# One scope for the GRU and the attention projections, a query scale from a bound, and edge tables fetched ahead

## The chip, the core and the metric

The kernel runs on one core of a Trainium2 chip. The metric is the device time of one execution in microseconds (us). The kernel before took 2023.43 us (median of three runs, 2017.8 to 2029.15). A change of under about half a per cent, some 10 us, can't be told from no change here.

## The reference

A graph of N = 3125 nodes with 256 features and 53125 edges goes through four layers, each added to its input and normalised over the features. Cut to what matters:

```python
x = ln(x + relu(gcn(relu(gcn(x, W1, b1)), W2, b2)))        # layer 0: two aggregations
msg = h[src] + relvectors[edge_type]                       # layer 1: third aggregation, then a GRU cell
gi = segment_sum(msg, dst) @ w_ih.T + b_ih;  gh = h @ w_hh.T + b_hh
r, z = sigmoid(i_r + h_r), sigmoid(i_z + h_z);  n = tanh(i_n + r * h_n)
x = ln(x + (1 - z) * n + z * h)
x_norm = layernorm(x, ln_g, ln_b)                          # layer 2: attention over the edges
q, k, v = x_norm @ Wq.T + bq, x_norm @ Wk.T + bk, x_norm @ Wv.T + bv
dk, dv = silu(edge_attr @ Wdk.T + bdk), silu(edge_attr @ Wdv.T + bdv)
attn = silu(sum(q[dst] * k[src] * dk, axis=1)) * cutoff(edge_weight)
x = ln(x + segment_sum(v[src] * dv * attn, dst) @ Wo.T + bo)
x = ln(x + gcn(x, W) )                                     # layer 3: one aggregation
```

## The kernel before, in words

Nodes stand in 25 tiles of 128 rows (`NODE_TILES`), and five tiles make a round (`SLOTS`, `ROUNDS`). The program is a row of scopes; in each the five engines have an instruction stream of their own, written out by hand in program order, and wait for each other on semaphores. Where a scope ends all engines meet. Nothing else sets the order: no planner, only the order of the code and the waits. SP and POOL start the DMAs, so an SP queue is served in the order written.

First come scopes that build a dense 0/1 adjacency and a copy of it in main memory (`adj_copy`). `layers` then runs three aggregations, each as seven chunks of up to 512 columns: a chunk is 100 matmuls on TensorE (L1012; 25 tiles, two halves, two parts) and one with the biases (L1029). While the third runs, ACT (L1070) and DVE (L1196) split pieces of the edge attributes into a rounded float16 part and the rest, and SP stores them (L881). `STEPS` numbers the 21 chunks g; the third aggregation has g = 14 to 20, j = 0 to 6.

`PowerScale` finds a power of two for rounding. DVE leaves a peak per partition, TensorE spreads it over all partitions (`on_tensor`, L526, waits for `peaked`), DVE takes the largest and works out the power in six small operations (`on_vector`, L531 to L537).

`gru_update` (888 to 1056.5 us) takes one tile after another: a transpose (L1315), 16 matmuls (L1331 to L1342), DVE adds the biases (`take`, L1393 and L1395), and once a round is taken, `update` does the element-wise rest and the norm (L1401 to L736), with the first two takes of the next round in its gap. Its DVE first splits the edge weights (`split_dkv`, with a PowerScale of their measured peak); its loops over the rounds are loops of the hardware (`Fori`).

`attention_inputs` (1056.5 to 1155 us) normalises each tile with gain and shift (L1468 to L1473, a round ahead), transposes, multiplies (L1533, L1536), and DVE takes q (L1478) and k, v (L1480). POOL clears `total` first (L1556), makes the inverse root of each round's variances (L745), and stores k, v by rounds. After each round DVE finds q's peak (L1485); a PowerScale of it ends the scope.

`attention_edges` has two scopes. `split` (1155 to 1164.6 us) loads six tables and rounds q into float16 parts, five pieces on ACT (L1603) and five on DVE (L1611). `edge` runs 110 groups of four steps of 128 edges: SP loads the attributes (L1675, a ring of five groups) and the destinations (L1680, two groups), POOL gathers k, v rows (L1733, a ring of five groups), TensorE makes the edge terms (L1749 to L1751), picks q (L1764) and sums (L1777, L1783), ACT and DVE do the rest; a group's first product on DVE is its "pair" (L1887). A `Fori` body holds 50 groups. SP also brings the first block of `adj_copy` back in 25 pieces (L1697) into the room of q.

`ending` multiplies by Wo, norms, and does the last aggregation with `adj_copy` in seven blocks, four of them loaded at its start (L2001).

## Time and profile before

| what | value |
| --- | --- |
| profiled execution | 2023.18 us |
| its span, first to last instruction | 2021.5 us |
| mean granted TensorE clock | 0.887 |
| busy: PE, DVE, ACT, POOL | 1714.4 (85%), 1325.4 (66%), 848.5 (42%), 576.5 us (29%) |
| DMA | 278.95 MB, mean 138 GB/s |

The page's slices give each engine's busy share over the span; TensorE's row is full in most of it and has holes at the start, and where one scope follows another. Shares are means over stages with different limits, so the profile is read by stretches: in each, what the engine that ends last waited for. PE is TensorE, PEld its weight load, DVE VectorE, ACT ScalarE, POOL GpSimd, SP SyncE; a q behind a name is the engine's sequencer or queue. PEclk is the granted clock as a share of 2.4 GHz (0.50 is 1.2 GHz).

### The profile page before, as it was taken

How to read it: one execution, taken by the hardware profiler on the slowest of the kernel's cores; microseconds unless marked ns; L12 is line 12 of the kernel's file. 1: busy time of each engine (PE TensorE's matmuls, PEld its weight loads, DVE VectorE, ACT ScalarE, POOL GpSimd, SP SyncE). 2: the span in 40 equal slices, each digit the busy share in tenths (PEclk: the TensorE clock that was granted, in tenths of full speed). 3: DMA queues.
4: the chain of work that ended last, by engine and by line, in shares of the span. 5: the costliest groups of instructions: out<-in, count | busy, mean ns of one | idle time of the engine just before them, and what ended most of it. 6: DMA issues, size and time to landing. Idle time of an engine off the chain costs nothing. (4 is left out here: it accounts for less than half of the span.)

```text
span 2021.5 us, 39424 instructions
## 1 busy us (share of the span) xinstructions
PE 1714.4 (85%) x8963; PEld 1018.7 (50%) x8964; DVE 1325.4 (66%) x3164; ACT 848.5 (42%) x1616; POOL 576.5 (29%) x567
## 2 busy tenths in 40 slices
PE   4656666599999979959958679999979999998998
PEld 2434444244655534435535346666646666656555
DVE  8877777534434421125778759999969999987323
ACT  2056666300011211112221148888868888875100
POOL 1000000201101100000011077777767777741000
PEclk8555555799999989979988879999989999999999
DMA  3000000684434453452211278888868888848300
GB/s 97 0 5 0 0 0 0 238 295 140 140 92 126 124 172 107 124 170 59 75 44 52 90 230 241 237 238 240 239 198 238 239 234 240 239 145 260 103 21 24
DMA packets 231906, 278.95 MB, mean 138 GB/s; under 512 B 79882, under 2 KB 195260, under 8 KB 231726
## 3 DMA queue, kind: packets, MB, share of 16 engines
q1 hardware_dynamic: 190477, 134.89, 23.1%
q0 software_dynamic: 41264, 142.11, 22.7%
q8 instruction: 74, 1.21, 0.2%
q14 instruction: 91, 0.74, 0.1%
HBM read 225.47 MB, written 51.43 MB: 137 GB/s over the span
## 5 line engine op out<-in xcount | busy, mean ns | idle before, releaser
L1733 POOL DMA_INDIRECT edge_kv<-kv,edges_src_row x440 | 486.8, 1106 | 144.0 <-issue 135.0
L1810 ACT ACTIVATE edge_d_kv<-edge_ps_d,third_d_scale 128x512 f32<-128x512 f32 x440 | 264.7, 681 | 11.4 <-PE edge_ps_d L1751 10.2
L1012 PE MATMUL layers_sums<-first_adj 128*128 128x512 f16 (+2 forms) x1200 | 231.0, 354 | 0.0
L1783 PE MATMUL edge_ps_m<-edge_message,edge_hot 128*128 128x256 f32 x880 | 218.0, 391 | 7.4
L1895 DVE SCALAR_TENSOR_TENSOR edge_prod<-edge_prod,edge_d_kv 128x256 f32<-128x256 f32 x440 | 188.0, 431 | 42.3 <-ACT edge_d_kv L1810 0.7
L637 ACT ACTIVATE first_adj<-build_part 128x1200 f32 x136 | 159.1, 1170 | 103.1 <-PE build_part L671 72.1
L1749 PE MATMUL edge_ps_d<-third_w_high,edge_attr 128*128 128x512 f16 x440 | 169.1, 384 | 17.7 <-issue 10.7
L1012 PEld LDWEIGHTS layers_sums<-first_adj 128*128 128x128 f16 x1200 | 117.4, 98 | 114.3 <-issue 7.2
L1783 PEld LDWEIGHTS edge_ps_m<-edge_message,edge_hot 128*128 128x128 f32 x880 | 152.6, 190 | 38.8 <-issue 0.3
L1750 PE MATMUL edge_ps_d<-third_w_low,edge_attr 128*128 128x512 f16 x440 | 169.0, 384 | 0.0
L1751 PE MATMUL edge_ps_d<-third_bias_parts,third_bias_row 128*128 128x512 f16 x440 | 168.8, 384 | 0.0
L1887 DVE TENSOR_TENSOR edge_prod<-edge_ps_q,edge_kv 128x512 f32<-128x512 f32 x220 | 140.8, 681 | 25.7 <-PE edge_ps_q L1764 24.4
L671 PE MATMUL build_part<-build_col_hot,build_row_hot 128*128 128x200 f16 x816 | 151.8, 355 | 0.0
L1012 PE MATMUL layers_sums<-first_adj,layers_held 128*128 128x512 f16 (+2 forms) x700 | 140.2, 363 | 13.6 <-DVE layers_held L1079 13.6
L1826 ACT ACTIVATE edge_hot<-edge_spot_hot,edge_weight 128x128 f32<-128x128 f16 x440 | 139.2, 390 | 0.4 <-DVE edge_weight L1901 0.4
L1908 DVE TENSOR_TENSOR edge_message<-edge_kv,edge_d_kv 128x1024 f32<-128x1024 f32 x110 | 133.7, 1216 | 0.0
L1764 PE MATMUL edge_ps_q<-edges_q_parts,edge_pick 128*128 x880 | 114.1, 273 | 0.0
L1835 ACT ACTIVATE third_total<-edge_ps_m 128x768 f32 x110 | 89.2, 811 | 54.2 <-DVE third_total L1916 54.2
L1012 PEld LDWEIGHTS layers_sums<-first_adj,layers_held 128*128 128x128 f16 x700 | 69.4, 99 | 82.9 <-issue 18.9
L1196 DVE SCALAR_TENSOR_TENSOR first_tables<-first_tables,all_attr_scale 128x416 f16<-128x416 f32 x64 | 40.4, 650 | 106.5 <-ACT first_tables L1070 106.3
L665 PE MATMUL build_part<-build_zero 128*128 128x8 f16 x408 | 31.4, 171 | 92.7 <-ACT first_adj L637 72.0
L1764 PEld LDWEIGHTS edge_ps_q<-edges_q_parts,edge_pick 128*128 128x128 f16 x880 | 86.2, 98 | 34.1 <-issue 0.6
(339 smaller groups left out, 2505.3 us busy)
## 6 DMA issues: line engine op xcount, KB each, us to landing
adj_copy<-first_adj SPq DMA_DIRECT2D x5, 3200.0 KB
edge_dst_all<-dst_place SPq DMA_DIRECT2D x110, 128.0 KB
edge_attr<-attr_parts SPq DMA_DIRECT2D x440, 32.0 KB
first_tables<-attr_t POOLq DMA_DIRECT2D x32, 416.0 KB, 4.1
first_tables<-attr_t SPq DMA_DIRECT2D x64, 208.0 KB, 2.6
attr_parts<-first_tables SPq DMA_DIRECT2D x128, 104.0 KB, 2.5
ending_ring<-adj_copy SPq DMA_DIRECT2D x4, 3200.0 KB
edge_kv<-kv,edges_src_row POOLq DMA_INDIRECT x440
```

The source lines that it names most:

```text
L637: nc.scalar.activation(later.rearrange("p s (j w) -> p j s w", w=BUILD_W), part[:, m % 2, 2 * SLOT_COLS:].rearrange("p (j c) -> p j c", c= ...
L671: last = nc.tensor.matmul(to, row_hot[:, slot, k // 2, :, k % 2], col_hot[:, slot, k // 2, :, k % 2], start=first, stop=True, skip_group_c ...
L1012: last = nc.tensor.matmul(sums[:, g % 2, h, 0:width(c)], parts(p, s)[:, part * D + h * P:part * D + (h + 1) * P], matrix(p, c, s), start=( ...
L1733: nc.gpsimd.indirect_dma_start(kv[:, step % (RING * G), :], None, io["kv"], bass.IndirectOffsetOnAxis(ap=src_row[:, step:step + 1], axis=0 ...
L1749: nc.tensor.matmul(ps_d[:, k, :], attr[:, slot * G + k, :], w_high[:, :], start=True, stop=False)
L1750: nc.tensor.matmul(ps_d[:, k, :], attr[:, slot * G + k, :], w_low[:, :], start=False, stop=False)
L1751: nc.tensor.matmul(ps_d[:, k, :], bias_row[:, :], bias_parts[:, :], start=False, stop=True).then_inc(multiplied, 1)
L1764: last = nc.tensor.matmul(ps_q[:, k // 2, k % 2, :], pick[:, m % 2 * G + k, :], q_parts[:, bass.ds(at, 1), part, :].rearrange("p a f -> p ...
L1783: last = nc.tensor.matmul(to, hot[:, m % 2 * G + k, :], message[:, m % 2 * G + k, :], start=(k == 0), stop=True, skip_group_check=True)
L1810: nc.scalar.activation(d_kv[:, m % 2 * G + k, :], ps_d[:, k, :], ACT.Silu, scale=d_scale[:, 0:1]).then_inc(activated, 1)
L1887: nc.vector.tensor_tensor(prod[:, two:two + 2, :], ps_q[:, b, :, :], kv[:, slot * G + 2 * b:slot * G + 2 * b + 2, 0:D], ALU.mult).then_inc ...
L1895: nc.vector.scalar_tensor_tensor(prod[:, slot, :], prod[:, slot, :], 1.0, d_kv[:, slot, 0:D], ALU.mult, ALU.mult, accum_out=score[:, slot: ...
```

## The change

The GRU and the projections become one function, `dense`, in one scope, with the rounds written out instead of looped. DVE does the first round's attention norm ahead of the GRU's last `update`. The peak of q is no longer measured: its scale comes from a bound, made of the weights' and norms' peaks in the third aggregation (`scale_peaks`, ten operations on DVE after the splits of j = 4; two spreads on TensorE after half of chunk g = 19; twelve small operations after the splits of j = 5). The edge weights' scale is made there too. Each tile of q is rounded when it is taken (ACT `q_round`, DVE `q_rest`), and the scope `split` is gone. At the start of `dense` SP loads the first rows ahead of the weights, and at its end it loads the edge tables, the first destinations and the first attributes. k, v are stored from the buffers `gates` and `news`. The first block of `adj_copy` comes back at the start of `ending`, in five pieces.

TensorE's rows at the end of the third aggregation, first of before, then of the change (L1012 is L1019 there, L1029 is L1039):

```order
L1029 MATMUL layers_sums<-layers_w,layers_b 128x512 x2
L1012 MATMUL layers_sums<-first_adj 128x384 x100
L1029 MATMUL layers_sums<-layers_w,layers_b 128x384 x2
L1012 MATMUL layers_sums<-first_adj 128x256 x100
L1029 MATMUL layers_sums<-layers_w,layers_b 128x256 x2
```

```order
L1019 MATMUL layers_sums<-first_adj 128x384 x52
L526 MATMUL layers_turned<-all_ident,layers_w_peak 128x128
L526 MATMUL layers_turned<-all_ident,layers_q_peak 128x128
L1019 MATMUL layers_sums<-first_adj 128x384 x48
L1039 MATMUL layers_sums<-layers_w,layers_b 128x384 x2
```

The two spreads stand between the 52nd and the 53rd of 100 matmuls of the 384 wide chunk.

DVE's rows around the splits of j = 4, first of before, then of the change (`first_tables` rows are splits, `layers_staged` takes a chunk out of PSUM):

```order
L1196 SCALAR_TENSOR_TENSOR first_tables<-first_tables,all_attr_scale 128x416 x5
L1182 TENSOR_SCALAR layers_staged<-layers_sums 128x384
L1196 SCALAR_TENSOR_TENSOR first_tables<-first_tables,all_attr_scale 128x416 x4
L1182 TENSOR_SCALAR layers_staged<-layers_sums 128x256
L1196 SCALAR_TENSOR_TENSOR first_tables<-first_tables,all_attr_scale 128x416 x3
```

```order
L1226 SCALAR_TENSOR_TENSOR first_tables<-first_tables,all_attr_scale 128x416 x5
L1122 TENSOR_SCALAR layers_dkv_bias<-layers_dkv_bias,all_attr_scale 128x4
L1124 TENSOR_REDUCE layers_w_peak<-layers_y 128x1
L1125 TENSOR_REDUCE layers_row_peak<-layers_dkv_bias 128x1
L1126 TENSOR_TENSOR layers_w_peak<-layers_w_peak,layers_row_peak 128x1
L1128 TENSOR_REDUCE layers_gain_peak<-layers_y 128x1
L1129 TENSOR_REDUCE layers_shift_peak<-layers_y 128x1
L1130 TENSOR_REDUCE layers_row_peak<-layers_b 128x1
L1131 TENSOR_REDUCE layers_q_peak<-layers_w 128x1
L1132 SCALAR_TENSOR_TENSOR layers_gain_peak<-layers_gain_peak,layers_shift_peak 128x1
L1134 TENSOR_TENSOR layers_q_peak<-layers_q_peak,layers_gain_peak 128x1
L1135 SCALAR_TENSOR_TENSOR layers_q_peak<-layers_q_peak,layers_row_peak 128x1
```

The ten operations stand behind all five splits of j = 4 and ahead of the take of the 384 wide chunk.

DVE's rows where the attention norm of the first round starts, first of before, then of the change (`third_x` is the GRU's normed result):

```order
L726 TENSOR_SCALAR gru_spread<-gru_mean_var 128x5
L736 TENSOR_SCALAR third_x<-gru_y,gru_mean_var,gru_inverse 128x256 x5
L81 UNCONDITIONAL_BRANCH
L1457 UNCONDITIONAL_BRANCH
L1464 BN_STATS qkv_stats<-third_x 128x6 x5
L723 BN_AGGR qkv_mean_var<-qkv_stats 128x2 x5
L726 TENSOR_SCALAR qkv_spread<-qkv_mean_var 128x5
L1468 TENSOR_SCALAR qkv_y<-third_x,qkv_mean_var,qkv_inverse 128x256
```

```order
L739 TENSOR_SCALAR third_x<-dense_y,dense_mean_var,dense_inverse 128x256 x5
L1548 BN_STATS dense_q_stats<-third_x 128x6 x5
L726 BN_AGGR dense_q_mean_var<-dense_q_stats 128x2 x5
L729 TENSOR_SCALAR dense_q_spread<-dense_q_mean_var 128x5
L1553 TENSOR_SCALAR dense_q_y<-third_x,dense_q_mean_var,dense_q_inverse 128x256
L1556 TENSOR_TENSOR dense_q_y<-dense_q_y,dense_gain 128x256
L1558 TENSOR_TENSOR dense_q_y<-dense_q_y,dense_shift 128x256
```

Before, these rows stand behind the GRU's last norm and the crossing to the next scope (the two branches); now they stand behind the norm of the fourth round, ahead of the last `update`.

The diff, cut, and without lines of which only the indentation changes:

```diff
 def layers(nc, io, keep):
...
+        w_power = PowerScale(sc, keep["w_scale"][:, :], turned[:, 1, :], "w_")
+        q_power = PowerScale(sc, keep["q_scale"][:, :], turned[:, 2, :], "q_")
...
+                if j == 2:
...
+                    load_for_scales()
                 split_pieces(2, j)
...
+                    if s == 3 * TURN and g == 2 * CHUNKS_IN + 5:
+                        w_power.on_tensor(nc, pe, keep["ident"][:, :])
+                        q_power.on_tensor(nc, pe, keep["ident"][:, :])
...
+            def scale_peaks():
+
+                dve.wait_ge(scale_in, 16 * 7)
+                own(nc.vector.tensor_scalar(dkv_bias[:, :], dkv_bias[:, :], keep["attr_scale"][:, 0:1], 1.0 / BIAS_ROW,
+                                            ALU.mult, ALU.mult))
+                own(nc.vector.tensor_reduce(w_power.peak[:, :], y[:, 0:2, :], AX.XY, ALU.max, apply_absolute_value=True))
...
+                nc.vector.nop().then_inc(w_power.peaked, 1)
...
+                nc.vector.nop().then_inc(q_power.peaked, 1)
...
+                if p == 2 and j == 4:
+                    scale_peaks()
+                if p == 2 and j == 5:
+                    w_power.on_vector(nc, dve, own)
+                    q_power.on_vector(nc, dve, own)
...
-def gru_update(nc, io, keep):
+def dense(nc, io, keep):
...
+            load_rows(0, 0)
+            load_agg(0, 0)
+            load_rows(0, 1)
+            sp.dma_start(w_in[:, :, :], io["w_in"].rearrange("(h p) n -> p h n", p=P)).then_inc(w_loaded, 16)
+            load_agg(0, 1)
+            sp.dma_start(w_hid[:, :, :], io["w_hid"].rearrange("(h p) n -> p h n", p=P)).then_inc(w_loaded, 16)
...
+            for i in range(1, ROUNDS):
...
+                if i == 2:
+                    for name, one_row in (("src_row", False), ("column", True), ("packed", True), ("place", False),
+                                          ("cut", False), ("same", False)):
...
+            for n in range(EDGE_RING * GROUP_TILES):
+                sp.dma_start(keep["attr"][:, n, :], io["attr_parts"][:, bass.ds(at[n], P)]).then_inc(
+                    keep["attr_in"][n // GROUP_TILES], 16)
...
+            def q_round(n):
+                act.wait_ge(q_taken, n + 1)
+                nc.scalar.activation(q_parts[:, n, 0, :], q_now[:, n % SLOTS, :], ACT.Identity,
+                                     scale=keep["q_scale"][:, 0:1]).then_inc(q_high, 1)
...
+            q_copy(0)
+            q_copy(1)
             tanhs(ROUNDS - 1)
+            for n in range(2, NODE_TILES):
+                q_copy(n)
+                q_round(n - 2)
...
+            def q_rest(n):
+                dve.wait_ge(q_high, n + 1)
+                nc.vector.scalar_tensor_tensor(q_parts[:, n, 1, :], q_now[:, n % SLOTS, :], keep["q_scale"][:, 0:1],
+                                               q_parts[:, n, 0, :], ALU.mult, ALU.subtract).then_inc(q_low, 1)
...
+            for i in range(ROUNDS - 1):
...
+                if i == 1:
+                    split_dkv(dve, own)
+            dve.wait_ge(qkv_in, 64)
+            q_statistics(0)
...
+                q_normalise(0, k)
+            update(ROUNDS - 1)
+            for i in range(ROUNDS):
+                if i + 1 < ROUNDS:
+                    q_statistics(i + 1)
                 for k in range(SLOTS):
...
+                    q_take(i, k)
+                    if i + 1 < ROUNDS:
+                        dve.wait_ge(q_turned, i * SLOTS + k + 1)
+                        q_normalise(i + 1, k)
+                    n = i * SLOTS + k
+                    if n >= 3:
+                        q_rest(n - 3)
...
-        with Scope(nc, "split") as sc:
...
-                load_dst(0, 0)
-                load_dst(1, 1)
...
-                for m in range(RING):
-                    load_attr(m, at[m * G:m * G + G])
...
-                            if m in (1, 6):
-                                bring_back(i * 2 + m // RING)
...
+            for i in range(GROUPS):
+                tiles = slice(i * SLOTS, (i + 1) * SLOTS)
+                sp.dma_start(ring[0][:, tiles, :], io["adj_copy"][:, tiles, columns(0)]).then_inc(first_in[i], 16)
             for c in range(1, RING):
                 bring_back(c)
...
+                    if s % SLOTS == 0:
+                        pe.wait_ge(first_in[s // SLOTS], 16)
```

## Rows read from the trace of the kernel before

**Rows 1.** Busy time by stretch: us, engines busy (xcount), PEclk, DMA share, GB/s

```profile
1172.00:1815.00 643.00, 612.84 (x3181) 378.08 (x3181) 568.30 (x1646) 503.09 (x1096) 481.70 (x436) 0.98 0.79 231
```

**Rows 2.** Timeline, third aggregation: start, us, engine, line, operation, out<-in, count, [idle<-releaser]

```profile
845.68 16.43 PE L1012 MATMUL layers_sums<-first_adj 128*128 128x384 f16 x100
...
857.10 0.65 DVE L1196 SCALAR_TENSOR_TENSOR first_tables<-first_tables,all_attr_scale 128x416 f16<-128x416 f32 x1 [2.53 <-ACT first_tables L1070]
```

**Rows 3.** Timeline, the scale of the edge weights at the start of the GRU

```profile
892.83 0.69 DVE L1256 TENSOR_REDUCE gru_peak<-gru_dkv 128x1 f32<-128x512 f32 x1
...
894.52 0.80 PE L526 MATMUL gru_turned_ps<-all_ident,gru_peak 128*128 128x128 f32 x2 [16.98 <-DVEq L1259]
...
895.68 0.15 DVE L532 TENSOR_SCALAR gru_top<-gru_top 128x1 f32<-128x1 f32 x1
```

**Rows 4.** Timeline and busy time by stretch, after an idle stretch of TensorE

```profile
746.09 3.75 PE L1029 MATMUL layers_sums<-layers_w,layers_b 16*128 16x512 f32 x4 [7.25 <-DMA layers_w<-rel_counts]
...
746.00:748.00 2.00, 1.91 (x3) 0.90 (x4) 0.00 (x0) 0.00 (x0) 0.00 (x0) 0.50 0.04 8
...
752.00:754.00 2.00, 2.00 (x9) 0.82 (x8) 0.24 (x1) 0.00 (x0) 0.00 (x0) 0.78 0.94 296
```

**Rows 5.** Timeline and DMA issues (KB each, us to landing), start of the GRU

```profile
888.21 0.53 SPq L1274 DMA_DIRECT2D gru_dkv<-w_dkv  x1
...
900.93 2.00 PE L1331 MATMUL gru_ps<-gru_w_in,gru_agg 128*128 128x512 f32 x2
...
gru_w_hid<-w_hid SPq DMA_DIRECT2D x1, 768.0 KB, 6.0
```

**Rows 6.** Timeline, end of the GRU and start of the projections

```profile
1034.73 0.69 DVE L1393 TENSOR_TENSOR gru_gates<-gru_ps,gru_gate_bias 128x512 f32<-128x512 f32 x1 [1.72 <-PE gru_ps L1342]
...
1039.89 0.69 DVE L1393 TENSOR_TENSOR gru_gates<-gru_ps,gru_gate_bias 128x512 f32<-128x512 f32 x1 [3.87 <-PE gru_ps L1342]
...
1041.21 1.77 DVE L1401 TENSOR_TENSOR gru_news<-gru_news,gru_gates 128x256 f32<-128x256 f32 x5
...
1057.50 6.07 POOL L1556 MEMSET third_total<- 128x7168 f32 x1 [2.70 <-POOLq L84]
...
1064.95 0.41 DVE L1468 TENSOR_SCALAR qkv_y<-third_x,qkv_mean_var,qkv_inverse 128x256 f32<-128x256 f32 x1 [1.35 <-POOL qkv_inverse L745]
...
1071.17 1.72 DVE L1464 BATCH_NORM_STATS2 qkv_stats<-third_x 128x6 f32 x5
```

**Rows 7.** Timeline, end of the projections and the split stage

```profile
1135.30 1.48 DVE L1485 TENSOR_REDUCE qkv_peaks<-third_q  x1
...
1146.54 0.68 DVE L1480 TENSOR_TENSOR qkv_result<-qkv_ps,dense_b_qkv 128x512 f32<-128x512 f32 x1
...
1155.17 6.37 ACT L1603 ACTIVATE edges_q_parts<-third_q,all_q_scale 128x1280 f16<-128x1280 f32 x5 [13.75 <-PEq L84]
...
1156.57 7.40 DVE L1611 SCALAR_TENSOR_TENSOR edges_q_parts<-third_q,all_q_scale,edges_q_parts 128x1280 f16<-128x1280 f32 x5 [5.45 <-ACT edges_q_parts L1603]
```

**Rows 8.** Timeline, start of the edge loop

```profile
1164.64 0.82 SPq L1680 DMA_DIRECT2D edge_dst_all<-dst_place  x2
...
1172.02 0.58 PE L1749 MATMUL edge_ps_d<-third_w_high,edge_attr 128*128 128x512 f16 x1 [5.96 <-DMA edge_attr<-attr_parts]
...
1177.33 1.29 DVE L1887 TENSOR_TENSOR edge_prod<-edge_ps_q,edge_kv 128x512 f32<-128x512 f32 x2 [8.43 <-PE edge_ps_q L1764]
...
1211.34 1.28 DVE L1887 TENSOR_TENSOR edge_prod<-edge_ps_q,edge_kv 128x512 f32<-128x512 f32 x2
```

**Rows 9.** Timeline and costliest groups (busy, mean ns): gathers, and pairs at the loop boundary

```profile
1193.52 1.25 POOL L1733 DMA_INDIRECT edge_kv<-kv,edges_src_row  x1 [0.30 <-issue]
...
L1733 POOL DMA_INDIRECT edge_kv<-kv,edges_src_row x440 | 486.8, 1106 | 144.0 <-issue 135.0
...
1465.12 1.28 DVE L1887 TENSOR_TENSOR edge_prod<-edge_ps_q,edge_kv 128x512 f32<-128x512 f32 x2
...
1483.97 1.29 DVE L1887 TENSOR_TENSOR edge_prod<-edge_ps_q,edge_kv 128x512 f32<-128x512 f32 x2 [12.95 <-PE edge_ps_q L1764]
```

More of the change, by code:

```diff
@@ new lines, in _ @@
+            at = nc.values_load_multi_w_load_instructions(
+                keep["column"][0:1, 0:EDGE_RING * GROUP_TILES], engines=[mybir.EngineType.SP], min_val=0,
+                max_val=EDGES_P - P, skip_runtime_bounds_check_because="the chip counted these tiles itself")[1]
+            for m in range(2):
+                row = io["dst_place"].rearrange("t e -> (t e)")[m * GROUP_TILES * P:(m + 1) * GROUP_TILES * P]
+                sp.dma_start(keep["dst_all"][:, m * GROUP_TILES:(m + 1) * GROUP_TILES, :].rearrange("p k e -> p (k e)"),
+                             row.partition_broadcast(P)).then_inc(keep["dst_in"][m], 16)
@@ L1381, in _ @@
             dve.sem_inc(ready, SLOTS)
-            split_dkv(dve, own)
-            dve.wait_ge(consts, 64)
+            dve.wait_ge(biases, 32)
             own(nc.vector.tensor_tensor(gate_bias[:, 0:2 * D], b_in[:, 0:2 * D], b_hid[:, 0:2 * D], ALU.add))
@@ L1554, in _ @@
+            for n in range(NODE_TILES - 3, NODE_TILES):
+                q_rest(n)
         @block.gpsimd
@@ L1567, in attention_edges @@
     LOOPS = -(-GROUPS // BODY)
-    RING = 5
+    RING = EDGE_RING
     LAST = (LOOPS - 1) * BODY
```

1022 lines of the change are left out of this document (493 added, 529 removed).

## The prediction

> **What bounds the kernel now.** I read three views. The first is the table of busy time by stretch. In the edge loop, 1172 to 1815 us, TensorE is busy 612.84 of 643 us, DVE 568.30 and POOL 481.70, at a clock of 0.98 [rows 1]. This stage is a ring of engines near their limit, and the change takes no work out of it but 25 transfers. The second view is the timeline where one scope follows another: there TensorE has nothing to do, and what ends the hole is a chain of DMA, DVE and crossing. The third is the timeline of the third aggregation, where TensorE runs without a gap: whatever it is made to wait for there is lost. So the change shortens the holes and puts a wait into a full stretch, and each is priced by itself.
>
> **A. The bound in the third aggregation: +10.8 us.** The 384 wide chunk runs from 845.68 for 16.43 us [rows 2]. The two spreads stand after 52 of its 100 matmuls, so TensorE arrives at 845.68 + 0.52 x 16.43 = 854.2. The peaks come from DVE, which first finishes its five splits: the last begins at 857.10 and takes 0.65 [rows 2]. It waits for its data (idle 2.53 on ACT, itself behind SP's transfers), so it can't come sooner. Then ten operations: a reduction over 512 elements takes 0.69, a small one 0.15 [rows 3]. Two of 512, three of 256 (estimate 0.4, between 0.15 and 0.69) and five small ones, with about 0.04 between them, make 1.4 + 1.2 + 0.75 + 0.4 = 3.8. The second peak is there at 861.6, its spread (two passes, 0.80 [rows 3]) ends near 862.4. TensorE has stood still 8.2 us. Everything behind it (the take on DVE and ACT, further splits, SP's stores, the crossing) hangs on this chunk, so the 8.2 pass on in full. Then the clock: after 7.25 us without work, TensorE came back at 0.50, that is 1.2 GHz, and the stretch from 752 to 754 still shows 0.78 [rows 4], so from 746.1 until about 752.9 it ran at half speed: 6.8 us, 3.4 of them lost. Of these I count 2.6, since the spreads are in the 8.2. A shorter hole would keep the clock: the bounds are +8 and +13. The twelve small operations behind j = 5, some 2.3 us at 0.15 to 0.3 each, lie where DVE waits for the last chunk on TensorE; cover gone, they would cost just that. SP's seven added loads go out two chunks before their use.
>
> **B. The start of the GRU: -3.2 us.** SP's first load starts at 888.21, the first matmul with weights at 900.93: 12.7 us [rows 5]. In between stood four loads and a PowerScale for the edge weights, then the GRU's weights, then the rows. The second weight took 6.0 us to land [rows 5]. Now it is the sixth load. At some 0.5 us per issue (0.53 [rows 5]) it goes out at +3, lands at +9, and the first matmul comes at +9.5. The biases land later, but DVE needs them only for the first take. `split_dkv` moves behind the second `update` on DVE, 4.7 us of work against pauses of 3.87 and 1.72 per round [rows 6]. Bounds 0 (the weights land no sooner, queued behind more rows) and -5.
>
> **C. The end of the GRU and the projections: -9.3 us.** DVE now does ten us of attention norm before the last `update`: statistics 1.72 and about 1.9 with POOL's root, then 6.22 from 1064.95 to 1071.17 for five tiles [rows 6], 9.9 in all. Its pauses there, 1.72 and 3.87 [rows 6], take 5.6. So `update`, at 1041.21 [rows 6], starts 4.3 later, at 1045.5. Up to the next scope, whose first row is at 1057.50, it took 16.3 [rows 6]; about 1.0 was the crossing, so it ends at 1060.8. There the second round's statistics start, which before started at 1071.17 [rows 6]: -10.4. What went is the crossing, the first norm, and POOL's 6.07 us of clearing [rows 6], now done where POOL has no other work. After it each round loses the peak, 1.48 [rows 7], and gains five `q_rest`. A rest of 1280 elements takes 7.40/5 = 1.48 [rows 7], one of 416 takes 0.65 [rows 2]. So 256 cost 0.30 by the one and 0.40 by the other; I take 0.42 with the gap. Four rounds: 4 x (2.1 - 1.5) = +2.4; in the fifth DVE has pauses and only the peak counts, -1.3. Sum -10.4 + 1.1 = -9.3, bounds -6 and -12.
>
> **D. The split stage: -9.5 us.** The last take ends at 1146.54 + 0.68 = 1147.22, ACT's rounding starts at 1155.17 and the edge scope's first load is at 1164.64 [rows 7, 8]. The 8 us up to 1155.17 (the last store of k, v, its landing, the crossing) stay; they also cover the last three `q_rest`. The 9.5 behind go, with SP's six table loads. Bounds -8 and -10.
>
> **E. The start of the edges: -8 us.** The first pair came at 1177.33, 12.7 after the scope's first load, the sixth at 1211.34, 46.7 after [rows 8]. TensorE waited 5.96 us for attributes [rows 8]; these, and the destinations on which DVE later waited, are now there. TensorE would start at about +1.4 and need the 5.3 us from 1172.02 to 1177.33 [rows 8], a little more at half clock: first pair +6.7 to +8.7. The gathers are next: a gather takes 1.106 and 135.0/440 = 0.31 between, 5.65 per group [rows 9]. The sixth group's first gather went out at 1193.52 [rows 9], +28.9; its four are out at +34.2, and the sixth pair can come when they have landed. No row shows that time; between 0 and the 6.0 of a large weight [rows 5] I take 2, so +36.2 instead of +46.7: -10.5. But the loop from there on took (1465.12 - 1211.34)/45 = 5.64 per group [rows 8, 9], as slow as the gathers themselves. The lead they had, some ten us, is what E spends. I take -8, near the lower bound of -10.5, as the row of the gathers says so; the other bound is 0.
>
> **F, G.** The 25 transfers gone from the edge loop: -0.5, between 0 and -3. Their data now loads at the start of `ending`, where several stages of arithmetic come before the first sum: 0; if its cover were gone, some us.
>
> **Sum.** 10.8 - 3.2 - 9.3 - 9.5 - 8 - 0.5 = -19.7. The profiled execution took 2023.18, the median is 2023.43, so both give 2003.5.
>
> **The rivals.** First, TensorE doesn't stall: the peaks are ready by 854.2, or the hole is too short for the clock. Then A is 0 and the time 2003.5 - 10.8 = 1992.7. For it speaks only that the splits depend on transfers, which could come earlier; against it, that they would have to be 7 us earlier. 10%.
>
> Second, E comes to nothing: DVE's products settle at the same distance behind the gathers as before, or the gathers set the pace of the first groups. For it speaks that both run at 5.64 and 5.65 per group; against it, that the lead of ten us was not used by anything. E between 0 and -2: about 2010.5. 18%.
>
> Third, on the slower side: the gathers become the bound and get slower. A gather is not of constant length: one took 1.25 where the mean is 1.106 [rows 9]. If, without a lead, DVE's work always lies on the gathers and each takes 1.25, a group takes 4 x (1.25 + 0.31) = 6.24, 0.6 more than now, and the 50 groups up to the loop's boundary lose 30 us. There TensorE stands still anyway (from 1465.12 to 1483.97 [rows 9]) and the gathers get their lead back. 2003.5 + 30 = 2033. It decides from a mean of about 1.18, where it eats 15 us, so most of the gain. Against it: the first gathers of before, without DVE beside them, were not much faster than the later ones. The Trainium skill has a rule that speaks for this case: "DMA: Bandwidth & Descriptors", on software against hardware descriptor generation, says that GpSimd writes the descriptors into SBUF and is locked out of it while DVE works in its two-port mode. By that rule the stretch depends on which DVE instruction lies beside a gather. The trace agrees in so far as the length varies from 1.25 down to below the mean. 8%.
>
> That the change doesn't do what it says would be the first of the ACT copies, placed ahead of the last tanh, holding the last `update`: 2 us more, inside the range.
>
> **How the numbers follow.** The forecast of 2003.5 has 64%, with a range of its own from 1996 to 2011. Half a per cent, 10 us, is what can be told from no change; faster means below 2013.3. The forecast gives 0.60 of faster and 0.04 of same, the first rival 0.10 of faster, the second 0.12 of faster and 0.06 of same, the third 0.02 of same and 0.06 of slower. Together 0.82, 0.12, 0.06. The range of 8 in 10 reaches to the first rival below, 1992, and past the second above, 2015.
>
> **What would show it.** A: two L526 rows between 854 and 863 with an idle time of some 8 us ahead, released by DVE, and PEclk 0.50 behind. B: the first matmul with weights 9 to 10 us after SP's first load of the stage. C: the second round's attention statistics right behind the last norm, rounds of near 17 us. D: no rows of 1280 elements; the edge scope 8 us after the last take. E: the sixth pair 36 to 39 us after the scope's start, and no wait for attributes. The forecast is wrong if gathers are waited for group after group, if the weights land later than +12, or if the stall passes the end of the splits by more than 5 us.

## The result and the profile after

The changed kernel takes 1999.66 us (median of four runs, 1996.59 to 2006.58), the kernel before 2024.74 (four runs, 2017.8 to 2029.15): a ratio of 0.9896, with a 95% interval from 0.9868 to 0.9923. The forecast of 2003.5 is 3.8 us off; some of the steps behind it are further off than that. The profiled executions took 1997.52 us (span 1995.7) and 2023.18 (span 2021.5), so 25.8 us of span are to be found.

Both timelines are cut at the same events, and the stretches between them compared:

| stretch | before | after | change | forecast |
| --- | --- | --- | --- | --- |
| start to the first matmul of the 384 wide chunk | 845.68 | 841.30 | -4.4 | 0 |
| A: to the first load of the next scope | 42.53 | 53.44 | +10.9 | +10.8 |
| B: to the first matmul with weights | 12.72 | 8.39 | -4.3 | -3.2 |
| C: to the second round's attention statistics | 170.24 | 157.97 | -12.3 | -10.4 |
| C: to the end of the last take | 76.05 | 73.48 | -2.6 | +1.1 |
| D: to the first load of the edge scope | 17.43 | 7.92 | -9.5 | -9.5 |
| E: to the last of the 110 pairs | 645.6 | 640.3 | -5.3 | -8 |
| F and the rest, to the end | 211.3 | 212.9 | +1.6 | -0.5 |

The first row is no gain: of the edits only SP's seven loads lie in it, and in the ten other profiles (the kernel before and the variants below) the chunk starts between 845.1 and 851.0, with those loads or without. It is scatter of the profiled execution. From the chunk on the change is -21.4 against a forecast of -19.7.

**A.** TensorE and DVE around the two spreads (timeline after: start, us, engine, line, operation, out<-in, count, [idle<-releaser]), then busy time by stretch with the granted clock, the third number from the right:

```profile
841.30 8.62 PE L1019 MATMUL layers_sums<-first_adj 128*128 128x384 f16 x52
...
852.54 0.65 DVE L1226 SCALAR_TENSOR_TENSOR first_tables<-first_tables,all_attr_scale 128x416 f16<-128x416 f32 x1 [2.27 <-ACT first_tables L1080]
...
854.55 0.79 PE L526 MATMUL layers_turned<-all_ident,layers_w_peak 128*128 128x128 f32 x2 [4.63 <-DVEq L1127]
...
857.05 0.16 DVE L1135 SCALAR_TENSOR_TENSOR layers_q_peak<-layers_q_peak,layers_row_peak 128x1 f32<-128x1 f32 x1
...
857.32 0.80 PE L526 MATMUL layers_turned<-all_ident,layers_q_peak 128*128 128x128 f32 x2 [1.98 <-DVEq L1137]
857.91 9.52 PE L1019 MATMUL layers_sums<-first_adj 128*128 128x384 f16 x48
...
882.97 1.10 PE L1039 MATMUL layers_sums<-layers_w,layers_b 16*128 16x256 f32 x4 [3.03 <-DMA layers_w<-rel_counts]
```

```profile
851.00:853.00 2.00, 0.00 (x0) 0.00 (x0) 0.46 (x1) 0.64 (x1) 0.00 (x0) 1.00 0.74 212
...
859.00:861.00 2.00, 2.00 (x8) 0.94 (x7) 0.00 (x0) 0.00 (x0) 0.00 (x0) 0.50 0.03 8
861.00:863.00 2.00, 2.00 (x14) 1.18 (x12) 0.00 (x0) 0.00 (x0) 0.00 (x0) 0.98 0.00 0
```

The chunk's second half begins 7.99 us after the first has ended (849.92 to 857.91), for just the reason given: the peaks come behind the last split. DVE's small operations run until 857.21, and the spreads are the last link. The clock, still at 1.00 from 851 to 853, is at 0.50 until about 861, and 48 matmuls take 9.52 instead of the 7.9 that they have at full speed (0.48 of the 16.43 in [rows 2]). The last row is the end of the aggregation: its bias matmuls wait 3.03 us for `rel_counts`, where it was 1.84 before.

**B.** Start of `dense`:

```profile
894.74 0.33 SPq L1316 DMA_DIRECT2D dense_x_in_rows<-x  x1
...
897.08 0.47 SPq L1326 DMA_DIRECT2D dense_w_hid<-w_hid  x1
...
903.13 2.90 PE L1396 MATMUL dense_ps<-dense_w_in,dense_agg 128*128 128x512 f32 x3 [4.34 <-DMA dense_w_hid<-w_hid]
```

The second weight is the sixth load, goes out at +2.3 and ends TensorE's wait at +8.4; in [rows 5] the matmul came at +12.7. Its landing takes 5.9 us, about as long as before (6.0).

**C.** DVE, TensorE and POOL from the fourth round's norm to the first rounded tile:

```profile
1030.77 1.69 DVE L739 TENSOR_SCALAR third_x<-dense_y,dense_mean_var,dense_inverse 128x256 f32<-128x256 f32 x5
1032.38 1.72 DVE L1548 BATCH_NORM_STATS2 dense_q_stats<-third_x 128x6 f32<-128x256 f32 x5
...
1045.86 1.77 DVE L1526 TENSOR_TENSOR dense_news<-dense_news,dense_gates 128x256 f32<-128x256 f32 x5
1046.31 2.05 PE L1434 MATMUL dense_ps<-dense_w_qkv,dense_q_x_t 128*128 128x256 f32 x4 [4.77 <-ACT dense_q_x_t L1476]
...
1061.10 1.72 DVE L1548 BATCH_NORM_STATS2 dense_q_stats<-third_x 128x6 f32<-128x256 f32 x5
...
1073.35 0.48 DVE L1573 SCALAR_TENSOR_TENSOR third_q_parts<-dense_q_now,all_q_scale,third_q_parts 128x256 f16<-128x256 f32 x1
```

From the norm to the last `update` there are 15.09 us here, 11.10 before (1030.11 to 1041.21 in the trace, the end in [rows 6]): the insert costs 4.0 of its 9.9 us. From that `update` to the next statistics there are 15.24 us instead of 29.96. The other lines are told with the experiments and below.

**D and E.** From the last take into the edge loop: TensorE, the gathers on POOL, and the pairs (the first, the sixth, the 51st, and the one behind the loop's boundary):

```profile
1133.90 0.68 DVE L1568 TENSOR_TENSOR dense_gates<-dense_ps,dense_b_qkv 128x512 f32<-128x512 f32 x1
...
1142.50 0.39 SPq L1712 DMA_DIRECT2D third_w_out<-w_out  x1
...
1143.52 1.16 POOL L1736 DMA_INDIRECT edge_kv<-kv,edges_src_row  x1 [0.71 <-issue]
1143.69 0.63 PE L1752 MATMUL edge_ps_d<-third_w_high,edges_attr 128*128 128x512 f16 x1
...
1147.65 1.01 POOL L1736 DMA_INDIRECT edge_kv<-kv,edges_src_row  x1 [0.30 <-issue]
...
1151.83 1.29 DVE L1890 TENSOR_TENSOR edge_prod<-edge_ps_q,edge_kv 128x512 f32<-128x512 f32 x2 [7.39 <-DMA edge_kv<-kv,edges_src_row]
...
1180.35 1.28 DVE L1890 TENSOR_TENSOR edge_prod<-edge_ps_q,edge_kv 128x512 f32<-128x512 f32 x2
...
1438.04 1.29 DVE L1890 TENSOR_TENSOR edge_prod<-edge_ps_q,edge_kv 128x512 f32<-128x512 f32 x2 [0.35 <-DMA edge_kv<-kv,edges_src_row]
1455.87 1.29 DVE L1890 TENSOR_TENSOR edge_prod<-edge_ps_q,edge_kv 128x512 f32<-128x512 f32 x2 [12.56 <-PE edge_ps_q L1767]
```

The split stage is gone: 7.92 us from the last take's end to the first load. TensorE works on attributes at +1.2, no wait for them is left. But the first pair, at +9.3, waits for its gather, and pairs go on to: these are DVE's waits in the loop (us in total, times, longest), of after and then of before, and the group of the gathers on the page of after (busy, mean ns, idle before):

```profile
DVE edge_prod L1890 <- DMA edge_kv<-kv,edges_src_row: 32.5, 36, 7.4
DVE edge_prod L1890 <- PE edge_ps_q L1767: 16.0, 8, 12.6
```

```profile
DVE edge_prod L1887 <- PE edge_ps_q L1764: 24.4, 6, 12.9
```

```profile
L1736 POOL DMA_INDIRECT edge_kv<-kv,edges_src_row x440 | 493.5, 1122 | 134.5 <-issue 133.6
```

Before, no pair waited for a gather; after, 36 do. The sixth pair is at +37.9 where it was at +46.7 [rows 8], 8.8 earlier. The 51st is at +295.5 where it was at +300.5 [rows 8, 9]: 3.9 of the 8.8 are given back, at 5.73 us per group ((1438.04 - 1180.35)/45) instead of 5.64.

### The profile page after: what moved, and what is told of

Its sections match the earlier page's. It is cut to its first block and busy times, and to the rows that moved or that the text cites. A ratio compares the mean times of both kernels' runs of the same rounds, so it can differ in the third digit from the quotient of the medians.

```text
span 1995.7 us, 38865 instructions
## 1 busy us (share of the span) xinstructions
PE 1720.3 (86%) x8963; PEld 1017.1 (51%) x8964; DVE 1308.0 (66%) x3186; ACT 844.4 (42%) x1629; POOL 584.3 (29%) x567
## 5 line engine op out<-in xcount | busy, mean ns | idle before, releaser
L1736 POOL DMA_INDIRECT edge_kv<-kv,edges_src_row x440 | 493.5, 1122 | 134.5 <-issue 133.6
L1019 PE MATMUL layers_sums<-first_adj 128*128 128x512 f16 (+2 forms) x1200 | 232.7, 356 | 0.0
L1898 DVE SCALAR_TENSOR_TENSOR edge_prod<-edge_prod,edge_d_kv 128x256 f32<-128x256 f32 x440 | 179.8, 426 | 29.4 <-ACT edge_d_kv L1813 0.5
L1752 PE MATMUL edge_ps_d<-third_w_high,edges_attr 128*128 128x512 f16 x440 | 168.9, 384 | 11.4 <-issue 10.3
L1019 PEld LDWEIGHTS layers_sums<-first_adj 128*128 128x128 f16 x1200 | 118.0, 99 | 115.2 <-issue 8.5
L1890 DVE TENSOR_TENSOR edge_prod<-edge_ps_q,edge_kv 128x512 f32<-128x512 f32 x220 | 141.2, 683 | 49.1 <-DMA edge_kv<-kv,edges_src_row 32.5
L1786 PEld LDWEIGHTS edge_ps_m<-edge_message,edge_hot 128*128 128x128 f32 x880 | 147.9, 190 | 44.2 <-issue 2.5
L1753 PE MATMUL edge_ps_d<-third_w_low,edges_attr 128*128 128x512 f16 x440 | 168.7, 383 | 0.0
L1019 PE MATMUL layers_sums<-first_adj,layers_held 128*128 128x512 f16 (+2 forms) x700 | 139.7, 362 | 9.9 <-DVE layers_held L1089 9.9
L1911 DVE TENSOR_TENSOR edge_message<-edge_kv,edge_d_kv 128x1024 f32<-128x1024 f32 x110 | 133.6, 1215 | 0.0
L1767 PE MATMUL edge_ps_q<-third_q_parts,edge_pick 128*128 x880 | 114.9, 273 | 2.0 <-DVE edge_prod L1890 1.9
L1019 PEld LDWEIGHTS layers_sums<-first_adj,layers_held 128*128 128x128 f16 x700 | 69.3, 99 | 78.9 <-issue 14.7
L1767 PEld LDWEIGHTS edge_ps_q<-third_q_parts,edge_pick 128*128 128x128 f16 x880 | 86.1, 98 | 36.7 <-issue 3.5
```

The costliest lines, as they stand in the source:

```text
L1019: last = nc.tensor.matmul(sums[:, g % 2, h, 0:width(c)], parts(p, s)[:, part * D + h * P:part * D + (h + 1) * P], matrix(p, c, s), start=( ...
L1736: nc.gpsimd.indirect_dma_start(kv[:, step % (RING * G), :], None, io["kv"], bass.IndirectOffsetOnAxis(ap=src_row[:, step:step + 1], axis=0 ...
L1752: nc.tensor.matmul(ps_d[:, k, :], attr[:, slot * G + k, :], w_high[:, :], start=True, stop=False)
L1753: nc.tensor.matmul(ps_d[:, k, :], attr[:, slot * G + k, :], w_low[:, :], start=False, stop=False)
L1767: last = nc.tensor.matmul(ps_q[:, k // 2, k % 2, :], pick[:, m % 2 * G + k, :], q_parts[:, bass.ds(at, 1), part, :].rearrange("p a f -> p ...
L1786: last = nc.tensor.matmul(to, hot[:, m % 2 * G + k, :], message[:, m % 2 * G + k, :], start=(k == 0), stop=True, skip_group_check=True)
```

## The experiments

**e1: the spreads one chunk later.** They go into the last chunk, of 256 columns.

```diff
-                    if s == 3 * TURN and g == 2 * CHUNKS_IN + 5:
+                    if s == 3 * TURN and g == 2 * CHUNKS_IN + 6:
```

> Changed kernel, but TensorE's two spreads of the peaks stand half way through the last chunk of the third aggregation (256 wide) instead of the one before. Theory: the peaks are ready long before TensorE gets there, so neither spread waits, the clock stays at 1.0, the 384 wide chunk takes 16.4 us again instead of 26.1 and the stage ends 42.5 us after that chunk's start instead of 53.4; the time falls by 9 to 11 us against the changed kernel, to about 1989. Rival: the stall was hidden behind DVE's splits and SP's stores, which end the stage anyway; then the idle time moves to another wait and the gain is under 3 us.

TensorE's timeline:

```profile
847.50 16.43 PE L1019 MATMUL layers_sums<-first_adj 128*128 128x384 f16 x100
...
871.06 0.39 PE L526 MATMUL layers_turned<-all_ident,layers_w_peak 128*128 128x128 f32 x2
871.28 0.39 PE L526 MATMUL layers_turned<-all_ident,layers_q_peak 128*128 128x128 f32 x2
```

Neither spread waits, the chunk is back at 16.4 us, and the stretch A is 42.6 (42.53 before). 1991.75 us (five runs), ratio 0.9832 [0.9812, 0.9852], an interval wholly below that of the change (0.9868 to 0.9923); the medians differ by 7.9 us. So the stall was a cost of the place, and all of A can be had back by one number in the code: this version beats both kernels. Its profiled execution, the slowest of the five, shows nothing of that in the sum: A is 10.8 shorter in it, but the chunk starts 6.2 later than in the change, `dense` takes 1.7 longer, for which no run shows a cause, and the edge loop 3.0 (51st pair at +298.3).

**e2: the spreads later in the same chunk**, after 84 of 100 matmuls.

```diff
-                    if s == 3 * TURN and g == 2 * CHUNKS_IN + 5:
+                    if s == 5 * TURN and g == 2 * CHUNKS_IN + 5:
```

> Changed kernel, but the two spreads stand after 84 of the 100 matmuls of the 384 wide chunk instead of after 52. Theory that the clock's part comes from the length of the hole: TensorE arrives 13.8 us into the chunk, waits 0 to 2 us instead of 6.6, the clock stays full, and the chunk takes 18 to 19 us. Rival: any wait there costs the clock too, and the chunk takes over 21 us.

TensorE's timeline, and busy time by stretch:

```profile
859.24 0.38 PE L526 MATMUL layers_turned<-all_ident,layers_w_peak 128*128 128x128 f32 x2
861.62 0.73 PE L526 MATMUL layers_turned<-all_ident,layers_q_peak 128*128 128x128 f32 x2 [2.00 <-DVEq L1137]
862.15 4.24 PE L1019 MATMUL layers_sums<-first_adj 128*128 128x384 f16 x16
```

```profile
862.00:864.00 2.00, 2.00 (x8) 0.99 (x8) 0.00 (x0) 0.00 (x0) 0.00 (x0) 0.50 0.00 0
```

The hole shrinks to one of 2.00 us, as the peaks' time says, but the clock falls behind it as well: 0.50 from 862 to 864, and 16 matmuls take 4.24 us instead of 2.6. The chunk lasts 20.8 us, between what the two theories gave, and the stretch A 47.1. One run, 1995.07 us. The length of a hole alone does not decide, either: behind the 3.03 us at the end of the aggregation (A above) the clock stayed at 1.00 in the change, and the four matmuls took 1.10 us as they did before.

**e6: the peaks ahead of the splits.** DVE makes the peaks before the five splits of j = 4.

```diff
+                if p == 2 and j == 4:
+                    scale_peaks()
...
-                if p == 2 and j == 4:
-                    scale_peaks()
```

> Changed kernel, but DVE makes the peaks ahead of the splits of j = 4 instead of behind them; TensorE's spreads stay after 52 of 100 matmuls. Theory: the peaks are ready some 5 us after the chunk starts, TensorE comes 8.6 us after it and doesn't wait; the chunk takes 16.4 to 17 us and the stage ends 42.5 to 43.5 us after the chunk's start (53.4 in the changed kernel). Rival: the splits, pushed back by 4 us, delay SP's stores and the end of the stage; then it ends 46 us or more after the chunk's start.

TensorE's timeline:

```profile
854.29 7.96 PE L1019 MATMUL layers_sums<-first_adj 128*128 128x384 f16 x48
865.56 2.89 PE L1039 MATMUL layers_sums<-layers_w,layers_b 16*128 16x384 f32 x4 [3.31 <-DMA layers_w<-rel_counts]
```

The spreads wait no more, but the splits start later, SP's queue stores them in order and issues the load of `rel_counts` behind them (18.1 us into the chunk, 13.8 in the change), and TensorE waits 3.31 us for that at the chunk's end. Then the clock is at 0.50 again. The stretch A is 47.8: the rival's side, and 5 us above e1. More than half of the stall that was mended on DVE stayed away, the rest came back through SP's queue. 2001.51 us, one run.

**e3: no fetch ahead.** The first destinations and attributes are loaded at the start of the edge scope; everything else is as in the change. Ahead of the dots the end of `dense` on SP, behind them the start of the edge scope:

```diff
...
-                sp.dma_start(keep["attr"][:, n, :], io["attr_parts"][:, bass.ds(at[n], P)]).then_inc(
-                    keep["attr_in"][n // GROUP_TILES], 16)
...
+            load_dst(0, 0)
+            load_dst(1, 1)
+            at = columns(0, RING)
+            for m in range(RING):
+                load_attr(m, at[m * G:m * G + G])
```

> Changed kernel, but the first two destinations and the first 20 attribute tiles are loaded at the start of the edge scope again, as before. Theory (the gain at the start is partly given back, since without a lead the gathers set the pace): first pair near +12.7 us from the scope's start, sixth near +46.7, then 5.64 us per group, the pair at the loop's end near +300 instead of +295.6; time 5 us above the changed kernel. Rival as I predicted: the whole shift of 8.8 us at the sixth pair lasts, time 8 to 9 us above. Second rival: no difference over 2 us.

First pair at +13.5, sixth at +47.8, 51st at +301.5, last at +647.1 (after: +9.3, +37.9, +295.5, +640.3), at 5.64 us per group, and gathers 11.7 us ahead of the 51st pair as before. So the fetch ahead gives 9.9 us at the sixth pair and 6.7 by the end; the theory held in sign and nearly in size. 2010.42 us (five runs), 0.9928 [0.9901, 0.9955]: the interval overlaps that of the change, and the difference of the medians, 10.8 us, is larger than the stretch explains. What it holds beyond 6.7 is scatter or lies elsewhere; the trace gives the 6.7.

**e5: three gathers for four.** From the sixth group on the fourth gather of each group is left out (those rows keep what lay there), and DVE waits for three; the rest is unchanged.

```diff
-                for k in range(G):
+                for k in range(G if g < RING else G - 1):
```

> Changed kernel; from the sixth group of edges on POOL gathers k, v rows for three of the four steps only (the fourth step reads rows left from an earlier group, so its products are left as they fall). Theory that the gathers set the pace of the first 50 groups: POOL then needs 4.3 us a group, DVE no longer waits for a gather, the groups fall back to 5.6 us and the pair at the loop's end (the 51st) comes at +288 to +291 from the scope's start instead of +295.6. Rival: the pace of 5.73 comes from the ring of the other engines; then it stays at +294 or later.

The waits of POOL, and of DVE, in the loop:

```profile
POOL edge_kv L1736 <- DVE edge_message L1911: 187.5, 91, 16.3
```

```profile
DVE edge_prod L1890 <- DMA edge_kv<-kv,edges_src_row: 10.3, 4, 7.5
```

POOL now waits for DVE to free the ring, and DVE waits for a gather four times, all in the first groups. From the sixth to the 51st pair a group takes 5.64 us; the 51st is at +292.2, not as early as expected. So the gathers are the slower party in the change, by 0.09 us per group, and the other engines alone do 5.64, not 5.6.

**e8 and e9: the gathers' start.** The lead could be restored by gathers that go out sooner. e8 is e1 with the clearing of `zero` moved from POOL to DVE; e9 also lets the first five groups' gathers go without waiting for DVE's opening signal.

```diff
...
-            nc.gpsimd.memset(zero[:, :], 0.0).then_inc(set_up, 1)
             for g in range(GROUPS):
-                pool.wait_ge(messaged, g + 1)
-                pool.sem_inc(tick, 1)
+                if g >= RING:
+                    pool.wait_ge(messaged, g + 1)
+                    pool.sem_inc(tick, 1)
...
+            nc.vector.memset(zero[:, :], 0.0).then_inc(set_up, 1)
```

> The kernel with the spreads in the last chunk, and in the edge scope DVE clears the zero tile instead of POOL, so that POOL's first instruction there is a gather. Theory that the gathers set the pace at the start: the first gather starts 0.6 to 0.8 us earlier against the scope's start and the sixth pair comes that much earlier (near +37.3); at the loop's end as much is left. Rival: TensorE or DVE set the sixth pair; it stays at +38.0.

> As the run before it (spreads in the last chunk, DVE clears the zero tile), and POOL's first five groups of gathers no longer wait for DVE's opening signal, since their slots are empty. Theory that the gathers set the pace at the start: the first gather starts 0.3 to 0.5 us after the scope's first load instead of 1.05, the first five pairs come 0.6 us earlier against it; the time is that of the kernel with the spreads in the last chunk within 2 us, some 8 us below the changed kernel and 33 below the kernel before. Rival: the first pairs are set by TensorE or DVE and don't move.

e8 missed its aim: the first gather still went out at +1.07, since it waited for the signal (1997.82 us, one run). In e9 it starts at +0.83, and the pairs hardly move (POOL's and DVE's timeline; the scope's first row is at 1136.81):

```profile
1137.64 1.16 POOL L1736 DMA_INDIRECT edge_kv<-kv,edges_src_row  x1 [7.22 <-POOLq L84]
...
1146.25 1.29 DVE L1890 TENSOR_TENSOR edge_prod<-edge_ps_q,edge_kv 128x512 f32<-128x512 f32 x2 [7.52 <-DMA edge_kv<-kv,edges_src_row]
```

The start moved by 0.2 us only, since the crossing now holds POOL and not the signal; the first four gathers take 5.2 us to issue and the pair starts 3.5 behind them, and this edit shortens neither. The loop of e9 ran at 5.64 per group, with gathers of 1108 ns on the mean and 15.8 us of waits for them; e1, whose loop has the same code, had 1126 ns and 30.8 us. A small lead was there, though: the sixth group's gathers go out at +28.0 (+29.1 in the change), and the sixth pair, at +37.9 all the same, starts 4.7 us behind the last of them instead of 3.4. By the 41st pair the 3.4 are reached. So the pace of e9 has two sources, about one us of lead and shorter gathers (see E below), and no run parts them. 1989.32 us (four runs), 0.9829 [0.9812, 0.9845]: the lowest median, but not to be told from e1.

**e4: the first norm behind the last update.** On DVE, and likewise on ACT and POOL, the first round's attention norm goes behind `update`.

```diff
...
+            update(ROUNDS - 1)
             dve.wait_ge(qkv_in, 64)
             q_statistics(0)
             for k in range(SLOTS):
                 q_normalise(0, k)
-            update(ROUNDS - 1)
```

> Changed kernel, but the first round's attention statistics and norm stand behind the GRU's last update instead of ahead of it. Theory: the last update ends 4 us earlier, the norm then takes 10 us in the open, so the second round's statistics come 6 us later, and TensorE no longer does the first three tiles during the update, so the first round takes 17 instead of 15.2 us: 6 to 8 us above the changed kernel. Rival: DVE's work is the same in sum, so only the 4 us change places with DVE's pauses: under 5 us.

From the first matmul with weights to the last `update` 139.1 us instead of 142.7, to the second statistics 164.1 instead of 158.0, to the last take 238.2 instead of 231.5. The theory's +6 to +8 held (+6.75); the 17 us for the first round did not, it took 15.8. 2009.09 us (four runs), 0.9928 [0.9906, 0.9951]; the interval overlaps that of the change, so the 6.75 are the trace's. So of the 12.3 us in C some 6 are the norm put into DVE's pauses.

**e7: ACT's loop written out, in the kernel before.** The rounds of the GRU were shorter by 0.9 us in the change, which nothing in the forecast gave. What stood in the kernel before, in the fourth round:

```profile
1001.37 1.28 ACT L1355 ACT_TABLE_LOAD   x1
...
1012.72 1.28 ACT L1359 ACT_TABLE_LOAD   x1
...
1014.67 1.47 DVE L1401 TENSOR_TENSOR gru_news<-gru_news,gru_gates 128x256 f32<-128x256 f32 x3 [1.28 <-ACT gru_gates L1359]
```

ACT loads a table twice in each turn of its hardware loop, and `update` waits 1.28 us for the sigmoid behind the second. Eight such rows stand between 918 and 1013; after the change there is one, at 933.32. The theory was that they are the 0.9 us, the rival that the other engines' loops are.

```diff
-            with act.Fori(0, ROUNDS - 1) as i:
+            for i in range(ROUNDS - 1):
```

> Kernel before, with one edit: ACT's loop over the GRU's rounds is written out instead of a hardware loop. Theory: the eight table loads of ACT in the GRU (1.28 us each, two a round) come from the loop and go but for one or two; the rounds take 26.9 instead of 27.8 us as in the changed kernel, and the last update starts 2.7 us earlier against the GRU's first matmul. Rival: the shorter rounds of the changed kernel come from the loops of the other engines; then the rounds stay at 27.8.

One load is left in e7:

```profile
933.03 1.28 ACT L1359 ACT_TABLE_LOAD   x1
```

Its first four `updates` come 26.6, 26.9 and 26.9 us apart, where they came every 27.8 us in the kernel before and come every 26.4 to 26.9 us in the change, with the loops of the other engines still in place. In the round shown, the sigmoid begins 1.69 us after the copy ahead of it in the kernel before (1012.32 to 1014.01, the load between them) and 0.28 us after it in e7, and the wait of `update` is gone. The loads are the cause; the branch of ACT's own loop went with them, and no row shows a cost of it. From the first matmul to the last `update` it gains 2.4 us, in a kernel of 2024.08 us (one run): too little to be seen in the total. The Trainium skill has a rule that fits, in "ScalarE activation tables: per-element evaluation and per-set limits", "Table sets in the compiler and the runtime": the back end places the table loads per block. The traces agree in so far as a loop's body, which starts with a copy and goes on to a sigmoid, has two loads in every turn, and straight code one in all.

## Why the prediction came out as it did

**A, +10.8, measured +10.9: the place and cause right, the parts not.** TensorE arrived after 8.6 us (8.5 forecast), the second peak was ready 15.9 us into the chunk (15.9: the operations are eleven and not ten and took 4.1 us instead of 3.8, and the last split began 0.2 earlier), and the hole with its spreads was 8.0 (8.2). The clock cost 1.6 and not 2.6: it fell already inside the hole (0.81 between 853 and 855 us, 0.50 from 855 on) and was back about 3 us after TensorE had work again, where the row that I took as the measure, [rows 4], shows 6.8 us at half speed behind 7.25 us without work. Here the first spread stands in the middle of the hole; that this is the reason was not tested. The bound that a shorter hole keeps the clock is not borne out: in e2 2.00 us cost it. The us that the clock did not cost came from the wait for `rel_counts`, 3.03 instead of 1.84. e3, e4 and e5, with the spreads at the same place, show 2.00, 1.93 and 1.78, so it is scatter of this execution, and in them A is 52.5, 52.3 and 53.3. e1, which has no hole, a clock of 1.00 and 1.45 us of that wait, has A at 42.6.

**B, -3.2, measured -4.3.** The order of SP's loads decides, as said. I had the sixth load at +3 and the matmul at +9.5; they came at +2.3 and +8.4, because the issues take 0.33 to 0.47 and not 0.53. Of this, 1.9 us are lost again before the first `update` (32.2 us from that matmul, 30.3 before). The trace shows where, in the same four matmuls of the first tile, first after, then before:

```profile
906.68 1.91 PE L1399 MATMUL dense_ps<-dense_w_in,dense_agg 128*128 128x256 f32 x4
```

```profile
903.75 1.03 PE L1334 MATMUL gru_ps<-gru_w_in,gru_agg 128*128 128x256 f32 x4
```

TensorE's clock is at 0.50 from 905 to 907 us and at 0.54 from 907 to 909, 4 to 6 us behind the first matmul with weights; before it was at 0.98 from 903 to 905, 2 to 4 us behind. The first tile's 16 matmuls take 8.1 us instead of 6.3, which is 1.8 of the 1.9; a matmul that starts sooner, but on a halved clock, was no term of the sum.

**C, statistics -10.4, measured -12.3.** The insert was priced at 4.3 and took 4.0, and the end of `update` at 15.3 and took 15.2: both by the way that was laid out. The difference comes from the GRU's rounds, which I left at their old length: from the first `update` to the fourth 80.2 us pass instead of 83.4, from which the 1.9 of B go off again. The word in the diff was "written out", I priced it at nothing, and the rows that priced it were in the trace of before: two loads of 1.28 us a round, one of them right ahead of `update`.

**C, the rounds: +1.1, measured -2.6, the wrong sign.** The rests cost what was reckoned, 0.48 us at a pitch of 0.40, and two full rounds are 0.37 longer (0.6 forecast). The first round is where the step failed: it takes 15.2 instead of the old 17.35, where I had put 0.6 on top. It has only two rests, not five, which is 1.2 less, and not the old round's two waits for TensorE, of 0.54 and 0.32 us, whose matmuls for the first tiles now lie beside the last `update`, at 1046.31 and later. In e4, where they can't, the round takes 15.8: the early matmuls are 0.6 of it. Some 0.6 of the 2.7 stays unexplained.

**D, -9.5, measured -9.5.** The crossing stayed, the stage went, and the last three rests fitted into the crossing.

**E, -8, measured -5: the step that was mis-sized.** The gathers of the sixth group went out at +29.1 (28.9 forecast) and were out at +34.4 (34.2). Then I took 2 us for their landing, between 0 and 6; the sixth pair starts 3.4 us behind (1176.92 to 1180.35), and over the first 20 groups it is 3.2 to 4.4. So the sixth pair came at +37.9, not +36.2. The larger miss is behind it: I let the loop run on at 5.64 per group, though I had written that the lead was what E spends. Without a lead the gathers set the pace, 5.73, and 45 groups give 3.9 us back. One of the forecast's own signs of being wrong, gathers waited for group after group, came true: 36 pairs wait, 32.5 us in all, though all but the first for less than 2 us. That is the second and third rivals' mechanism at a small size: the gathers did become the bound (e5), but their mean rose from 1.106 to 1.122 us and not to the 1.18 from which it would have turned the sign. At the loop's boundary TensorE stands still as before and the gathers get 12 us ahead again.

What lengthens a gather can be read off what DVE is doing when it starts. All 440 gathers of four profiles, sorted by the DVE line that runs at their start: mean length in us (and how many); lines of after. The 24 to 33 gathers left over start beside other lines.

| on DVE, as the gather starts | after | e1 | e9 | before |
| --- | --- | --- | --- | --- |
| nothing | 1.01 (49) | 1.01 (52) | 1.01 (58) | 1.01 (73) |
| the pair, L1890 | 1.01 (57) | 1.01 (55) | 1.01 (42) | 1.01 (18) |
| the score, L1898 | 1.14 (128) | 1.14 (129) | 1.14 (132) | 1.14 (143) |
| the fp16 product, L1877 | 1.07 (72) | 1.07 (68) | 1.07 (75) | 1.05 (78) |
| the product of messages, L1911 | 1.28 (103) | 1.30 (103) | 1.21 (105) | 1.21 (104) |
| of these, with 0.4 us or more of it still to run | 21 | 23 | 11 | 11 |
| mean of all 440 | 1.122 | 1.126 | 1.108 | 1.106 |
| mean without those of the row before it | 1.090 | 1.089 | 1.093 | 1.093 |

Two neighbours in e1, a gather that starts ahead of the product and one that starts inside it:

```profile
1204.40 1.01 POOL L1736 DMA_INDIRECT edge_kv<-kv,edges_src_row  x1 [0.30 <-issue]
1204.65 1.22 DVE L1911 TENSOR_TENSOR edge_message<-edge_kv,edge_d_kv 128x1024 f32<-128x1024 f32 x1
...
1216.36 1.21 DVE L1911 TENSOR_TENSOR edge_message<-edge_kv,edge_d_kv 128x1024 f32<-128x1024 f32 x1
...
1216.64 1.80 POOL L1736 DMA_INDIRECT edge_kv<-kv,edges_src_row  x1 [0.30 <-issue]
```

The first is not lengthened, though most of it lies beside the product. The second ends 0.87 us after the product does, and so do nearly all that start inside it: their length is 0.88 us plus what is left of the product, up to 2.07 us. In after, the 92 that start ahead of the product and reach into it take 1.06 us on the mean, the 245 that don't touch it 1.08. So lying beside the product costs nothing that can be seen; starting inside it does. That is why the mean differs by execution: 21 and 23 gathers start well inside the product in after and e1, 11 in e9 and in the kernel before, and without them the four means are within 0.004 us. With the gathers as the bound a group takes longer for each such start; what decides how many there are is open, and it was not tried to change that product.

The Trainium skill's rule on DVE's two-port mode, which stood with the third rival, can't be judged by these rows: none shows an instruction's mode. The Trainium skill's "GPSIMD Engine Reference", "Specifications", has a wider rule: the SBUF interfaces of GpSimd are shared with VectorE, with contention from DVE instructions in a two-port mode or with two SBUF inputs. The traces agree: the three lines that lengthen a gather (L1911, L1898, L1877) read two operands from SBUF, and the pair, which has one of its two in PSUM, lengthens none; of L1904, 0.15 us long with two operands of four columns, nothing can be seen.

**F and the rest, -0.5, measured +1.6.** The ending takes 1.1 us longer: TensorE's clock is at 0.50 for its first 5.8 us, where it was for some 4, and here it had fallen before the scope began. Nothing of F itself can be seen in it.

That the total was so near is luck: misses offset each other. What C gave beyond the forecast (-1.9 and -3.7) and B (-1.1) stand against E (+2.7) and the end (+2.1).

## What to carry to other kernels

Price a wait on a full engine by when its data are ready, and look for the next place at which nothing waits: here one chunk further on gives back nearly 11 us of the stretch, and 8 of the median. A fetch ahead that lets an engine start sooner spends the lead of its other supplier, so take the slower of the two paces for the groups that follow, not the old one. Where a gather's length varies, sort the gathers by what runs as they start, not by what they lie beside. And when a loop is written out, look at what its engines do at the head of each turn; a table load twice a round is a row of its own in the timeline.

## What the runs showed of the hardware

- ScalarE's loop in hardware held two table loads of 1.28 us in every turn; straight code had one in four rounds (e7).
- After a wait of 2.00 us TensorE's clock was at 0.50, and the 16 matmuls that followed took 4.24 us instead of 2.6 (e2). After two waits of 4.63 and 1.98 us, with a spread between them, it was at 0.50 until about 861 us (after).
- Behind a wait of 3.03 us the clock stayed at 1.00: the four matmuls took 1.10 us, as behind 1.84 us before (after).
- A gather of 128 rows takes 1.01 us where nothing runs on DVE as it starts. Four take 5.0 to 6.6 us to issue, 5.3 on the median (after, before, e1), and the product that needs them starts 3.2 to 4.4 us after the last is out where it waits for nothing else (after, first 20 groups).
- A gather that starts while DVE multiplies two float32 operands of 1024 elements, both in SBUF, takes 0.88 us plus what is left of that product, up to 2.07 us; one that starts 0.25 us ahead of it took 1.01 (e1).
